# Inverse half of a spectral layer: turned modes in two buffers, prepared a step further ahead

### What does this kernel compute?

```python
def _spectral_conv(h, w1, w2):
    xf = jnp.fft.rfft2(h)
    top = jnp.einsum('bixy,ioxy->boxy', xf[:, :, :M1, :M2], w1)
    bot = jnp.einsum('bixy,ioxy->boxy', xf[:, :, -M1:, :M2], w2)
    of = jnp.zeros(xf.shape, dtype=xf.dtype)
    of = of.at[:, :, :M1, :M2].set(top)
    of = of.at[:, :, -M1:, :M2].set(bot)
    return jnp.fft.irfft2(of, s=(h.shape[-2], h.shape[-1]))
...
for l in range(LAYERS):
    sc = _spectral_conv(h, w1r[l] + 1j * w1i[l], w2r[l] + 1j * w2i[l])
    pw = jnp.einsum('bihw,oi->bohw', h, pw_w[l]) + pw_b[l][None, :, None, None]
    y = sc + pw
    mean = y.mean(axis=(0, 2, 3), keepdims=True)
    var = y.var(axis=(0, 2, 3), keepdims=True)
    y = (y - mean) * jax.lax.rsqrt(var + EPS)
    y = y * gamma[l][None, :, None, None] + beta[l][None, :, None, None]
    h = jax.nn.gelu(y, approximate=False)
```

### What does the change do?

`T3` becomes two buffers. In a step of the loop TensorE turns the modes of quad q+1 behind chunks 0, 2, 4 and 5, and does the rows of quad q behind chunks 1, 3, 5 and 6; VectorE stages quad q+2 in two parts, at chunks 2 and 4. Ahead of the loop quads 0 and 1 are staged and quad 0 is turned. The tables map a chunk to the part done there.

```diff
-        T3 = ARENA[:, 4096:6144]
+        T3 = [ARENA[:, 4096 + i * 2048:6144 + i * 2048] for i in range(2)]
+        TURN_AT = {0: 0, 2: 1, 4: 2, 5: 3}
+        ROWS_AT = {1: 0, 3: 1, 5: 2, 6: 3}
+        STAGE_AT = {2: 0, 4: 1}
...
-        S3_CREDIT = 1
+        S3_CREDIT = 9
...
-            def inverse(L, q, i, prepare, finish):
+            def inverse(L, q, i, finish=True, prepare=True, ahead=True):
 
                 for k in range(NK):
                     if finish:
                         sums(L, q - 1, 1 - i, k)
-                    if prepare and k < 4:
-                        turn(L, q, i, k)
-                    if prepare and k >= 4:
-                        rows(L, q, k - 4)
+                    if prepare and k in ROWS_AT:
+                        rows(L, q, i, ROWS_AT[k])
+                    if ahead and k in TURN_AT:
+                        turn(L, q + 1, 1 - i, TURN_AT[k])
...
-                inverse(L, 0, 0, True, False)
+                for g in range(4):
+                    turn(L, 0, 0, g)
+                inverse(L, 0, 0, finish=False)
                 with pe.Fori(0, 3) as h:
-                    inverse(L, h * 2 + 1, 1, True, True)
-                    inverse(L, h * 2 + 2, 0, True, True)
-                inverse(L, 7, 1, True, True)
-                inverse(L, 8, 0, False, True)
+                    inverse(L, h * 2 + 1, 1)
+                    inverse(L, h * 2 + 2, 0)
+                inverse(L, 7, 1, ahead=False)
+                inverse(L, 8, 0, prepare=False, ahead=False)
...
-            def inverse(L, q, prepare, finish, ends):
+            def inverse(L, q, i, finish=True, ahead=True, ends=False):
                 for k in range(NK):
                     if finish and not (ends and k == NK - 1):
                         activate(L, 1, q - 1 + (k + 1) // NK, (k + 1) % NK)
                     if finish:
                         read_sum(L, q - 1, k)
-                    if prepare and k < 4:
-                        read_turned(L, q, k)
+                    if ahead and k in TURN_AT:
+                        read_turned(L, q + 1, 1 - i, TURN_AT[k])
...
-            def stage(L, q, i):
-
-                dve.wait_ge(s_mxe, MXE_CREDIT + L * 16 + 16)
-                dve.wait_ge(s_t3, (L * NQ + q) * 4 + 4)
-                for ri in range(2):
+            def stage(L, q, i, pieces=(0, 1)):
+
+                for ri in pieces:
+                    if ri == 0:
+                        dve.wait_ge(s_mxe, MXE_CREDIT + L * 16 + 16)
+                        dve.wait_ge(s_t3, (L * NQ + q) * 4 + 4)
                     dve.tensor_copy(yqv[i][:, :, :, :, ri], yv[:, :, ds(q * 4, 4), :, ri]).then_inc(s_yq, 1)
...
-            def inverse(L, q, i, prepare, finish, following=True):
+            def inverse(L, q, i, finish=True, prepare=True, following=True):
                 for k in range(NK):
-                    if prepare and k >= 4:
-                        read_rows(L, q, i, (k - 4) * 2)
-                        read_rows(L, q, i, (k - 4) * 2 + 1)
+                    if prepare and k in ROWS_AT:
+                        read_rows(L, q, i, ROWS_AT[k] * 2)
+                        read_rows(L, q, i, ROWS_AT[k] * 2 + 1)
                     if finish:
                         for late in ((k - 1, k) if k == 7 else () if k == 6 else (k,)):
                             stats(L, q - 1, late)
-                    if k == 2 and prepare and following:
-                        stage(L, q + 1, 1 - i)
+                    if following and k in STAGE_AT:
+                        stage(L, q + 2, i, (STAGE_AT[k],))
...
                 stage(L, 0, 0)
-                inverse(L, 0, 0, True, False)
+                stage(L, 1, 1)
+                inverse(L, 0, 0, finish=False)
```

More of the change, by code:

```diff
@@ L445, in turn, with rows @@
                 last.then_inc(s_t3, 1)
-            def rows(L, q, n):
+            def rows(L, q, i, n):
                 Q = L * NQ + q
@@ L457, in rows @@
                         last = pe.matmul(psS[s][64 * hh:64 * hh + 64, :], C3[64 * bp:64 * bp + 64, 64 * hh:64 * hh + 64],
-                                         T3[64 * bp:64 * bp + 64, n * 512:n * 512 + 512], start=True, stop=True)
+                                         T3[i][64 * bp:64 * bp + 64, n * 512:n * 512 + 512], start=True, stop=True)
                     last.then_inc(s_s3, 1)
@@ L609, in read_modes, with read_turned @@
                 act.activation(XY[:, ds(c * 2048 + u * 1024, 1024)], PS[i * 2 + u][:, :], ACT.Copy).then_inc(s_mxe, 1)
-            def read_turned(L, q, g):
+            def read_turned(L, q, i, g):
                 Q = L * NQ + q
@@ L615, in read_turned @@
                     act.wait_ge(s_s3, Q * 8 + 1)
-                t3 = T3.rearrange("p (o z kk) -> p o z kk", z=2, kk=16)[:, :, g // 2, (g % 2) * 8:(g % 2) * 8 + 8]
+                t3 = T3[i].rearrange("p (o z kk) -> p o z kk", z=2, kk=16)[:, :, g // 2, (g % 2) * 8:(g % 2) * 8 + 8]
                 act.activation(t3, psT[g % 2].rearrange("p (kk o) -> p o kk", o=64), ACT.Copy).then_inc(s_t3e, 1)
@@ L682, in layer @@
                 act.wait_ge(s_prm, 32 * (L + 1))
-                inverse(L, 0, True, False, False)
+                for g in range(4):
+                    read_turned(L, 0, 0, g)
+                inverse(L, 0, 0, finish=False)
                 activate(L, 1, 0, 0)
-                with act.Fori(1, NQ) as q:
-                    inverse(L, q, True, True, False)
-                inverse(L, NQ, False, True, True)
+                with act.Fori(0, 3) as h:
+                    inverse(L, h * 2 + 1, 1)
+                    inverse(L, h * 2 + 2, 0)
+                inverse(L, 7, 1, ahead=False)
+                inverse(L, NQ, 0, ahead=False, ends=True)
             layer(0)
@@ L858, in layer @@
                 stage(L, 0, 0)
-                inverse(L, 0, 0, True, False)
[L860 to L864, removed]
+                stage(L, 1, 1)
+                inverse(L, 0, 0, finish=False)
+                with dve.Fori(0, 2) as h:
+                    inverse(L, h * 2 + 1, 1)
+                    inverse(L, h * 2 + 2, 0)
+                inverse(L, 5, 1)
+                for q in range(6, 8):
+                    inverse(L, q, q % 2, following=False)
+                inverse(L, 8, 0, prepare=False, following=False)
                 scale_shift(L)
```

### What does the profiler show before the change?

How to read it: one execution, slowest core, us unless ns; L and a number is a source line. 1 busy time by engine, 2 the same in 40 slices (tenths; PEclk the granted TensorE clock), 3 DMA queues, 4 the chain that set the end, 5 groups by cost and what they waited for, 6 DMA issues and landing times. The chain is left out here.

```text
span 2845.0 us, 84333 instructions
## 1 busy us (share of the span) xinstructions
PE 2143.3 (75%) x33058; PEld 1356.7 (48%) x33058; DVE 1803.4 (63%) x3215; ACT 1749.9 (62%) x1969; POOL 260.1 (9%) x180
## 2 busy tenths in 40 slices
PE   2566778947779884787984776988788487888886
PEld 0233644425554442574442455444222166777775
DVE  4455457669647768854766974676100257999998
ACT  2333523446557675764776655767799436888886
POOL 0000000000000000000000000000000102444444
PEclk9788989978879996898997888999999788999999
DMA  5344659887459887755888755888544200000001
GB/s 176 144 151 156 231 192 317 296 275 260 156 207 302 298 308 244 255 200 189 313 291 279 251 180 207 282 309 306 164 153 153 62 1 2 0 0 0 0 0 22
DMA packets 198266, 521.69 MB, mean 183 GB/s; under 512 B 43548, under 2 KB 46684, under 8 KB 189916
## 3 DMA queue, kind: packets, MB, share of 16 engines
q1 hardware_dynamic: 187868, 485.63, 49.9%
q10 hardware_dynamic: 9216, 33.56, 3.1%
q0 software_dynamic: 1024, 0.27, 0.1%
HBM read 347.13 MB, written 172.23 MB: 183 GB/s over the span
## 5 line engine op out<-in xcount | busy, mean ns | idle before, releaser
L582 ACT ACTIVATE y_in<-y_in,bn_scale_shift 128x1024 f32<-128x1024 f32 x448 | 548.8, 1236 | 134.5 <-DMA y_in<-y_scratch 123.4
L624 ACT ACTIVATE row_modes<-ps,layer_params 128x1024 f32<-128x1024 f32 x256 | 285.2, 1114 | 375.3 <-PE ps L478 362.3
L747 DVE STREAM_TRANSPOSE arena<-y_in 128x1024 f32<-128x1024 f32 x256 | 305.3, 1222 | 199.7 <-ACT y_in L574 140.8
L386 PE MATMUL ps<-arena,c_w_forward 32*32 32x512 f32 x4096 | 211.2, 852 | 251.8 <-DVE mode_weights L754 126.0
L478 PEld LDWEIGHTS ps<-c_w_inverse,arena 64*128 64x128 f32 x4096 | 271.3, 202 | 230.1 <-issue 230.1
L472 PE MATMUL ps<-y_in,pointwise_w 64*64 64x512 f32 x2048 | 300.9, 656 | 82.9 <-DVE arena L789 73.6
L478 PE MATMUL ps<-c_w_inverse,arena 64*128 64x128 f32 x4096 | 321.8, 301 | 0.0
L795 DVE BATCH_NORM_STATS2 bn_stats<-row_modes 128x512 f32 (+1 forms) x256 | 172.4, 673 | 233.6 <-ACT row_modes L624 233.6
L789 DVE STREAM_TRANSPOSE arena<-ps 128x512 f32<-128x512 f32 x256 | 248.7, 1044 | 93.3 <-PE ps L457 90.9
L1108 POOL TENSOR_TENSOR tokens_normed<-tokens_normed,ffn_bias 128x768 f32<-128x768 f32 x120 | 219.0, 1825 | 231.8 <-DVE tokens_normed L1634 231.8
L1291 PE MATMUL pm<-w_ffn_centered,message_t 128*64 128x130 f32 x2880 | 188.7, 281 | 58.0 <-ACT message_t L1405 57.4
(11 more groups left out here) (186 smaller groups left out, 3285.0 us busy)
## 6 DMA issues: line engine op xcount, KB each, us to landing
y_in<-y_scratch SPq DMA_DIRECT2D x512, 512.0 KB, 4.9
mode_weights<-in_modew SPq DMA_DIRECT2D x64, 1024.0 KB, 7.4
y_scratch<-row_modes SPq DMA_DIRECT2D x256, 256.0 KB, 4.3
y_scratch<-row_modes SPq DMA_DIRECT2D x512, 128.0 KB, 4.5
y_scratch<-y_in ACTq DMA_DIRECT2D x64, 512.0 KB, 3.7
mode_weights<-x_parts SPq DMA_DIRECT2D x96, 72.0 KB
x_parts<-modes SPq DMA_DIRECT2D x12, 192.0 KB, 2.6
modes<-in_x SPq DMA_DIRECT2D x4, 384.0 KB, 4.5
```

The costliest lines, as they stand in the source:

```text
L386: last = pe.matmul(ps1[cb][32 * j:32 * j + 32, :], C1[row, wh, :], xts[i][row, j * 32:j * 32 + 32, wh, n * 16:n * 16 + 16], start=(wh == 0 ...
L582: act.activation(YC[:, k % 4, :], YC[:, k % 4, :], ACT.Gelu, bias=SS[:, 1:2], scale=SS[:, 0:1]).then_inc(s_hc, 1)
L624: act.activation(YO[k % 4], psY[k % 2][:, :], ACT.Identity, bias=PRM[:, 2:3]).then_inc(s_ye, 1)
L747: dve.transpose(XT[i][:, k * CH:k * CH + CH], YC[:, k % 4, :]).then_inc(s_xt, 1)
```

### How fast was the old version?

| | before |
|---|---|
| time, median of 3 runs | 2849.76 us (2848.38 to 2850.87) |
| time of the profiled execution | 2846.7 us |
| its span in the profile | 2845.0 us |
| PE busy | 2143.3 us, 75% |
| DVE busy | 1803.4 us, 63% |
| ACT busy | 1749.9 us, 62% |
| HBM read and written | 347.13 and 172.23 MB |

### What happened to the run time?

The kernel now needs 4.6% less time.

| | before | after |
|---|---|---|
| time, median (lowest to highest) | 2850.32 us (2848.38 to 2853.61) | 2721.38 us (2715.56 to 2723.56) |
| span of the profiled execution | 2845.0 us | 2721.5 us |
| ratio after / before | | 0.9543, 95% interval 0.9532 to 0.9554 |

The kernel is 128.9 us faster. The first place to look is one step of the inverse loop, in the same layer as the earlier trace rows. This is the timeline of PE of the kernel after; L475 are the first products of a chunk's sums, L460 the rows, L447 the turned modes.

The account below looks back on a forecast made before the run. TensorE was taken to set the inverse half's pace, with transfers just under its floor. Its terms summed to 31 us per layer, 124 us in all, lowered to about 108 us for chunk waits: 2742 us, between 2718 and 2785.

Parts of the forecast that it names:

- the starts: Staging ahead of each layer's inverse loop: the second staging was to cost about 1 us per layer.
- the slow clock behind the wait: Inverse loop, step boundary: granted clock 0.50 after the 2.36 us wait for VectorE's transposes; the change was to remove its cause.
- TensorE's floor: Inverse loop step: four chunks of 2.70 us with turned modes and four of 3.02 us with rows make 22.9 us.
- TensorE alone setting the pace: Inverse half: if only TensorE limits it, the gain is 31 us per layer, 124 us for four layers.
- waits on transfers: Inverse loop: some waits for chunks expected, a step taken at 23.7 us, so about 108 us of gain.
- a step of 23.7 us: Inverse loop: expected step length after the change, from 27.69 us, with some waits for chunks included.
- the last eight chunks: Eighth step of each layer's inverse loop, with sums alone: should fall by about 2 us.
- steps 1 to 6: Six steps per layer of the inverse loop: each should fall by about 4.2 us.
- step 7: Seventh step per layer of the inverse loop, without turned modes: should fall by about 5 us.
- the 380 GB/s of the busiest stretch: Inverse loop transfers: rate with DMA engines fully busy, at which a step's 8.4 MB takes 22 us, just under TensorE's floor.
- the second staging: Ahead of each layer's inverse loop: staging another quad was to cost about 1 us.
- the prediction's slow case: Inverse loop: transfers hold only 303 GB/s, steps stay, each layer starts 3 us longer: 2862 us; chance of slower 0.03.

### Why was the prediction right?

The forecast was 2742 us in a range of 2718 to 2785; 2721 us was measured, near the lower end. Direction and mechanism held, and the gain, forecast at 108 us, was 129.

**The main cause.** The kernel before did the last rows of four images at the very end of a step, and the next sums waited for VectorE's transposes of them. Now one chunk of sums lies between: TensorE's wait at the boundary between two steps falls from 2.36 to about 0.45 us, and the half clock behind it is gone. With the last rows put back behind the last chunk, and nothing else undone, the kernel took 2799.5 us and had lost 78 of the 129 us. With only the places inside a step moved in the kernel before, so that the last rows came one chunk earlier with one buffer and without turning a step ahead, it took 2764.2 us and had gained 87 (here and below against 2851.4 us for the kernel before in the same rounds). The rest, about 50 us, comes with the turning a step ahead and the even spread: with the last rows put back, 24 us of it showed in the first six steps of the four layers, 15 in the seventh ones, which have no turned modes left to do, and 11 in the starts.

**The boundary costs twice.** The prediction named the slow clock behind the wait as part of the cost. That was right: with the kernel before kept as it was and TensorE given 12 extra products in the wait, the time fell by 47 us to 2804.5 us, and a step from 27.7 to 26.2 us, while the sums still started 3.47 us after the last rows (3.45 before). So of the fall of a step from 27.7 to 23.4 us about 1.5 us is the clock. By the traces, the half clock stood in every step of the kernel before, and in the kernel after only behind the first sums of a layer, where a wait of 2.35 us is left. With the extra products, the granted clock behind the boundary was then 1.00, the higher of its two levels, 2.4 GHz, instead of 0.50, which is 1.2 GHz. The Trainium skill, "TensorE: Matmul & The Clock Gate", section "What's actually happening", says that "the default state is throttled, and activity releases the throttle"; these rows agree, 0.50 behind the wait and 1.00 with the wait filled.

**The step's floor.** The prediction put TensorE's floor at 22.9 us, from four chunks of 2.70 and four of 3.02 us. The kernel after takes 23.4 us with a wait of about 0.45 us in it, so the floor was right to 0.1 us. What turning a step ahead and spreading the work add to a step, beyond moving the last rows, is seen in the kernel with one buffer, whose step takes 24.8 us: there VectorE copies the next modes for 2.64 us just ahead of the first transposes, and the rows that follow one another in every chunk wait 1.13, 0.17 and 0.19 us.

**Terms that were mis-sized.** The prediction summed 124 us with TensorE alone setting the pace and took 16 us off for waits on transfers. It does not say how: a step of 23.7 us alone takes 0.2 us off each of 24 steps, and 108 comes out only if all 28 steps fall by 3.99 us, the last eight chunks gain nothing and the starts lose 4 us. A step here runs from the first sums of one quad of images to those of the next, seven to a layer; the start of a layer is the stretch from its first turned modes to its first sums; and the last eight chunks are the sums of the last quad, with nothing to prepare beside them. Taken piece by piece from the two traces, over four layers: steps 1 to 6 gave 101.1 us (667.0 to 566.0), as summed (6 x 4.2 x 4 = 100.8); step 7 gave 22.5 where 20 were summed; the last eight chunks lost 3.3 where 8 were to be gained; the starts gave 10.7 where 4 were to be lost. That makes 131.0 us, of which 7.4 went elsewhere in the profiled executions. That 131 lies so near the summed 124 is partly luck, since the errors of the last two terms, 11 us one way and 15 the other, nearly cancel.

The waits for transfers were put in the wrong place. The prediction lengthened a step to 23.7 us, because its 8.4 MB seemed to take 22 us at the 380 GB/s of the busiest stretch. But the steps came at about 23.4 us, with loads and stores at 350 to 355 GB/s over two stretches of 24 us, and in six steps (838 to 980 us) TensorE waited only 0.6 us for a loaded chunk. The transfers bind behind the loop, in the last eight chunks, which in the second layer grew from 19.00 to 19.90 us. There, with no turned modes and no rows between, the sums wait for ScalarE, and ScalarE for its loads. These are two rows of PE and one of ScalarE in the timeline after:

```profile
996.63 1.09 PE L475 MATMUL ps<-y_in,pointwise_w 64*64 64x512 f32 x8 [0.51 <-ACT y_in L587]
...
998.04 1.24 ACT L587 ACTIVATE y_in<-y_in,bn_scale_shift 128x1024 f32<-128x1024 f32 x1 [0.65 <-DMA y_in<-y_scratch]
...
999.43 1.09 PE L475 MATMUL ps<-y_in,pointwise_w 64*64 64x512 f32 x8 [0.62 <-ACT y_in L587]
```

A chunk takes 999.43 - 996.63 = 2.80 us here, although its products alone need about 2.1 (one chunk's sums in the loop, 861.40 to 863.5 us). Over the 20 us from 980 to 1000 us the DMA share was 1.01 and the rate 363 GB/s, less than the 380 that the prediction took from a stretch of 3 us. At 363 GB/s the 8.4 MB of a step would take 23.1 us, an estimate that lies between TensorE's floor of 22.9 and the measured step of 23.4 us. So a step is now near the limits of both TensorE and the transfers, and no run shows whether less work on TensorE would still shorten it. That the transfers bind in the last eight chunks is read from the trace; no experiment changed them.

The start of a layer had the wrong sign: the second staging was to cost about 1 us (the prediction's slow case has 3 us for the same thing), and the start became 2.7 us shorter. The rows of the first quad used to stand alone between waits, and TensorE ran them at the half clock, as the timeline of PE before shows:

```profile
836.15 1.99 PE L457 MATMUL ps<-arena,c_h_inverse 64*64 64x512 f32 x8 [2.16 <-DVE arena L789]
840.20 1.98 PE L457 MATMUL ps<-arena,c_h_inverse 64*64 64x512 f32 x8 [2.06 <-DVE arena L789]
```

In the timeline after, turned modes of the next quad stand between the rows:

```profile
805.94 1.09 PE L460 MATMUL ps<-arena,c_h_inverse 64*64 64x512 f32 x8 [1.64 <-DVE arena L799]
806.96 0.66 PE L447 MATMUL ps<-c_identity,arena 128*128 128x128 f32 x4
809.12 1.09 PE L460 MATMUL ps<-arena,c_h_inverse 64*64 64x512 f32 x8 [1.50 <-DVE arena L799]
```

A round of rows and transposes takes 809.12 - 805.94 = 3.18 us instead of 840.20 - 836.15 = 4.05. The granted clock, the third number from the end of a window, is 0.50 in this stretch before and 1.00 after:

```profile
832.00:840.00 8.00, 3.97 (x16) 0.65 (x16) 3.73 (x4) 2.03 (x2) 0.00 (x0) 0.50 0.00 0
```

```profile
806.00:812.00 6.00, 3.29 (x24) 1.22 (x24) 5.76 (x6) 1.77 (x3) 0.00 (x0) 1.00 0.00 1
```

The other kernels fit this, though none was made to test it: the four starts together took 71.0 us with the last rows put back, where turned modes also stand between the rows, and 80.0 us with one buffer and 83.6 us with the extra products, where none do.

**What stays open.** Outside the stretches summed above the profiled execution after took 7.4 us more than the one before. From the last sums of a layer to the first turned modes of the next it shows 230 to 234 us in the kernel after and 229 to 230 us before; with the last rows put back it is 231 to 233 us, with one buffer 229 to 231. No run isolated the 7.4 us, and they may be no effect of the change.

### What carries over to other kernels?

In a loop that prepares the next group while it finishes this one, look first at what the first instruction of a step waits for: if the producer is the last item of the step before, move it at least one item earlier, which here gave 87 of 129 us without any new buffer. A wait of TensorE is to be priced with the slow matmuls behind it, here 2.4 us of wait and 1.5 us of half clock. Where the wait can't be removed, harmless products inside it can be worth trying, as long as they end before it does.

### What did the runs show of the hardware?

The granted clock did not fall after every wait of the same length: with the last rows put back it stayed at 1.00 behind one wait of 2.34 us and was 0.54 behind one of 2.38 us, so that two neighbouring steps took 25.44 and 27.02 us. In that kernel it stayed up behind 7 of 28 such waits, and in the kernel before behind none. Loads and stores together held 350 to 355 GB/s over stretches of 24 us with a DMA share of about 1.0, and in six such steps TensorE waited only 0.6 us for them; where the chunks needed less of TensorE they ran at 363 GB/s, and then TensorE waited for them at nearly every chunk.
